# A first layer packed into six and a half K tiles, its half tile run beside a half tile of the third layer

**Profile.** The page is one execution under the profiler, slowest core; times in us unless marked ns, Lnnn a source line. Parts: engine busy times, 40 slices in busy tenths (PEclk is TensorE's granted clock), DMA queues, the critical chain, the costliest instruction groups (busy, mean ns, idle before and its releaser), DMA issues.

```text
span 1223.3 us, 17533 instructions
## 1 busy us (share of the span) xinstructions
PE 1182.7 (97%) x4054; PEld 762.6 (62%) x4054; DVE 1127.3 (92%) x1043; ACT 836.8 (68%) x1021; POOL 997.5 (82%) x643
## 2 busy tenths in 40 slices
PE   0699999999999999999999999999999999999999
PEld 0366666666666666666666666666666666666653
DVE  3699999999999999999999999999999999999960
ACT  2477766777776677777667777766777776677752
POOL 6688888888888888888888888888888888866640
PEclk9799999999999999999999999999999999999999
DMA  6886565576556556655655665565566556556200
GB/s 188 183 190 140 119 148 122 129 155 149 115 123 140 124 127 152 152 118 120 142 124 125 155 151 120 120 140 124 123 153 153 120 122 138 128 119 148 48 1 1
DMA packets 119953, 157.44 MB, mean 129 GB/s; under 512 B 82251, under 2 KB 88011, under 8 KB 111446
## 3 DMA queue, kind: packets, MB, share of 16 engines
q1 hardware_dynamic: 106694, 154.06, 54.3%
q0 software_dynamic: 10240, 2.64, 2.8%
q10 hardware_dynamic: 2960, 0.18, 0.2%
HBM read 152.93 MB, written 3.87 MB: 128 GB/s over the span
## 4 chain that ended last, share of the span: by engine, by line
PE 96%; DMA 1%; POOL 1%; issue 1%; ACT 0%; DVE 0%; ACTq 0%; SPq 0%; POOLq 0%
PE ps_layer L700 93%; PE self_ps L734 1%; POOL emb L396 1%; DMA x_rows<-emb 1%; PE h_straight L734 1%; PE h_turned L734 1%; PE ps_layer L734 1%; POOL z_lo L419 0%; ACTq L272 0%; DMA x_self<-x_rows 0%; DMA emb<-table,rows_all 0%; DMA bases_sb<-bases 0%; ACT h_turned L498 0%; ACT h_straight L491 0%; DVE z_pool L612 0%
## 5 line engine op out<-in xcount | busy, mean ns | idle before, releaser
L419 POOL TENSOR_TENSOR z_lo<-z_pool,z_hi 128x1024 fp32r<-128x1024 f32 x288 | 684.8, 2394 | 107.0 <-ACT z_hi L480 95.1
L700 PE MATMUL ps_layer<-z_nat,w_all 128*128 128x512 f32 (+1 forms) x1092 | 510.4, 597 | 32.0 <-DVE z_nat L612 32.0
L700 PE MATMUL ps_layer<-z_hi,w_hi 128*128 128x512 f32 (+1 forms) x958 | 469.6, 490 | 0.0
L700 PE MATMUL ps_layer<-z_hi,w_lo 128*128 128x512 f32 (+1 forms) x958 | 379.1, 396 | 0.0
L480 ACT ACTIVATE z_hi<-z_pool 128x1024 fp32r<-128x1024 f32 x288 | 303.4, 1053 | 81.7 <-DVE z_pool L612 70.1
L700 PEld LDWEIGHTS ps_layer<-z_nat,w_all 128*128 128x128 f32 (+1 forms) x1092 | 207.9, 191 | 210.1 <-issue 183.8
L396 POOL DMA_INDIRECT emb<-table,rows_now x290 | 276.7, 954 | 66.5 <-issue 59.4
L480 ACT ACTIVATE z_hi<-z_ps 128x1024 fp32r<-128x1024 f32 (+1 forms) x191 | 196.0, 1026 | 195.9 <-DVE z_ps L612 184.9
L700 PE MATMUL ps_layer<-z_lo,w_hi 128*128 128x512 f32 (+1 forms) x958 | 302.2, 396 | 6.4 <-POOL z_lo L419 6.4
L619 DVE TENSOR_TENSOR z_lo<-z_ps,z_hi 128x1024 fp32r<-128x1024 f32 (+1 forms) x191 | 233.7, 1224 | 5.0 <-ACT z_hi L480 5.0
L700 PEld LDWEIGHTS ps_layer<-z_hi,w_hi 128*128 128x128 f32 (+1 forms) x958 | 180.9, 189 | 88.3 <-issue 53.4
(11 more groups left out here) (49 smaller groups left out, 278.6 us busy)
## 6 DMA issues: line engine op xcount, KB each, us to landing
x_quad<-x_rows SPq DMA_DIRECT2D x256, 256.0 KB, 4.7
x_shift<-x_rows SPq DMA_DIRECT2D x288, 156.0 KB
x_quad<-x_rows SPq DMA_DIRECT2D x128, 128.0 KB
x_self<-x_rows SPq DMA_DIRECT2D x96, 78.0 KB
x_shift<-x_rows SPq DMA_DIRECT2D x96, 78.0 KB
emb<-table,rows_now POOLq DMA_INDIRECT x290
x_rows<-emb SPq DMA_DIRECT2D x153, 20.0 KB
w_all<-w SPq DMA_DIRECT2D x2, 1280.0 KB, 9.2
```

The costliest lines, as they stand in the source:

```text
L419: nc.gpsimd.tensor_tensor(part(z_lo, job, c, q), z_of(job, c, q), part(z_hi, job, c, q).bitcast(F32), ALU.subtract).then_inc(lo_made[PSPLI ...
L700: return nc.tensor.matmul(ps[bank][:], w[0:rows, at + t, :], v[0:rows, t, :], start=first and j is jobs[0] and t == 0, stop=last and j is ...
```

**Old kernel.**

- median of 3 runs: 1225.3 us (1224.51 to 1225.45)
- profiled execution, its span: 1225.15 us, 1223.3 us
- TensorE (PE) busy: 1182.7 us, 97%
- VectorE (DVE) busy: 1127.3 us, 92%
- GpSimd (POOL) busy: 997.5 us, 82%
- ScalarE (ACT) busy: 836.8 us, 68%
- TensorE in the chain that ended last: 96%
- granted TensorE clock, mean: 0.994

**Task.**

```python
B, F, D = (1024, 39, 16); HIDDEN = [128, 128, 128]
e = jnp.stack([tbl_f[ids[:, f]] for f in range(39)], axis=1)
h = e
for i, (W, b) in enumerate(zip(Ws, bs)):            # W0 (39*39, 128), W1 and W2 (39*64, 128)
    Wr = W.reshape(F, h.shape[1], 128)
    z = jnp.einsum('bfd,bgd->bfgd', e, h)
    cur = jax.nn.relu(jnp.einsum('bfgd,fgl->bld', z, Wr) + b[None, :, None])
    if i != 2: h, direct = cur[:, :64], cur[:, 64:]
    else: direct = cur
    outs.append(direct)
z = jnp.concatenate(outs, axis=1).sum(-1)
h = jnp.concatenate([z, dense_ctx], axis=1)
h = jnp.maximum(h @ W_top1 + b_top1, 0.0)
h = jnp.maximum(h @ W_top2 + b_top2, 0.0)
y = h @ W_top3
```

**Change tried.** Layer 0: the 780 pairs of fields are laid out anew. Six tiles are filled to 128 rows (the 11 spare rows of tiles 0 and 1 take pairs at distance 6, those of tiles 2 to 5 are zeroed once) and the seventh has 64 rows, in partitions 0 to 63. Layers 1 and 2: field 9 stands in two quarters of tile 9, so that straight tile 9 of layers 1 and 2 has weights in partitions 64 to 127 alone. TensorE then contracts the first layer's tile of 64 rows (bank 0) and the third layer's straight tile 9 (rows 64 to 127, bank 2) with two matmuls of K = 64, one behind the other, in all chunks but the last. For that job 8N2 comes first in layer 2. Besides: one of the two `r01` sums is moved from layer 1's products into layer 0's, ScalarE makes `h_turned` of layer 1 before layer 2's first split, GpSimd's gathers get four buffers in place of two and other places between its splits, and the row loads get some more, smaller DMAs.

```diff
-        self.parts = P0 if layer == 0 else P
+        self.parts = LEFT if layer == 0 and t0 == T0 - 1 else P
...
-        2: "0Q2 2N2 4N2 6Q2 8N2 10S2 12Q2 14Q2 16S2 18Q2"}
+        2: "8N2 0Q2 2N2 4Q2 6N2 10S2 12Q2 14Q2 16S2 18Q2"}
...
+SELF_LOADS = SPT + 1
+SHIFT_LOADS = (SPT + 1, SPT, SPT, 2)
+QUAD_LOADS = (QUADS, QUADS, QUADS + 1)
+QUAD_FIELDS = [list(range(0, 10)), list(range(10, 19)) + [9], list(range(19, 29)), list(range(29, 39))]
...
-        emb = [sb(f"emb{i}", [P, GATHERS * D]) for i in range(2)]
+        emb = [sb(f"emb{i}", [P, GATHERS * D]) for i in range(QS)]
...
# GpSimd
-            def gather_rows(c, q):
-                wait_apart(pool, x_stored, X_STORE * (c - 1))
+            def gather_rows(i, c, q):
+                wait_apart(pool, x_stored, X_STORE * (c - 2))
+                wait_apart(pool, emb_in[(q - 2) % QS], 16 * GATHERS * (i + (q - 2) // QS + 1))
...
                     split_lo(lo1[0], c, q)
+                    split_lo(lo1[1], c, q)
                     if more:
-                        gather(q + 3, 0, 1)
-                    split_lo(lo1[1], c, q)
+                        gather(q + 3, 1, 2)
                     split_lo(lo1[2], c, q)
                     if more:
-                        gather(q + 3, 1, 4)
+                        gather(q + 3, 2, 5)
                     split_lo(lo1[3], c, q)
                     if more:
-                        gather(q + 3, 4, 8)
-                    split_lo(lo2[0], c, q)
...
+                        gather(q + 3, 5, GATHERS)
+                    for j in lo2:
+                        split_lo(j, c, q)
...
# ScalarE
                     relu_h(1, jobs1[-1], c)
+                    relu_h_turned(1)
                     split_hi(splits2[0], c, q)
-                    relu_h_turned(1)
-                    split_hi(splits2[1], c, q)
...
# VectorE
+            nc.vector.memset(x_shift[P - R:P, 2:T0 - 1, :], 0.0).then_inc(shift_cleared, 1)
...
-                    layer(jobs1, c, q, wait1, {7: sum2_before, 8: sum01_before})
+                    layer(jobs1, c, q, wait1, {7: sum2_before})
                     if not (last and q == QS - 1):
-                        layer0(jobs0, c, q, c + 1)
+                        layer0(jobs0, c, q, c + 1, {2: sum01_before})
+                    else:
+                        sum01_before()
                     layer(jobs2, c, q, wait2)
...
# TensorE
+            def contract_side_by_side(left, j, c, q):
+                assert left.kind == j.kind == NAT and j.n == 2 and j.tx + j.n == TX and not j.turned
+                z_left, z, w2_at = z_nat[ring(left, c, q)], z_nat[ring(j, c, q)], W_AT[2] + j.t0
+                pe.wait_ge(z_made[NAT], count(left, c))
+                pe.wait_ge(ps_free[2], c + 1)
+                pe.wait_ge(z_made[NAT], count(j, c))
+                nc.tensor.matmul(ps[0][:], w_all[0:LEFT, left.t0, :], z_left[0:LEFT, 0, :], start=False, stop=True)
+                nc.tensor.matmul(ps[2][:], w_all[LEFT:P, w2_at + 1, :], z[LEFT:P, 1, :], start=True, stop=False)
+                nc.tensor.matmul(ps[2][:], w_all[:, w2_at, :], z[:, 0, :], start=False, stop=False
+                                 ).then_inc(z_used[NAT], 2)
...
-                        contract(jobs0, c, q, 0, c + 2)
+                        contract(jobs0[:-1], c, q, 0, c + 2, closes=False)
+                        contract_side_by_side(jobs0[-1], jobs2[0], c, q)
+                        contract(jobs2[1:], c, q, 2, opens=False)
...
-                    contract(jobs2, c, q, 2, c + 1)
+                        contract(jobs2, c, q, 2, c + 1)
```

More of the change, by code:

```diff
@@ L26 @@
 SPT = P // F
-P0 = SPT * F
+SPARE = P - SPT * F
+SELF0 = F - SPARE
+NEAR, FAR = 6, 13
+LEFT = 64
 T0 = -(-SHIFTS // SPT)
@@ L110, in sem @@
             return ctx.enter_context(nc.semaphore(name))
-        ids_all = sb("ids_all", [P, CHUNKS, GATHERS], I32)
         bases_sb = sb("bases_sb", [P, GATHERS], I32)
@@ L145, in cin_tower @@
         stage = x_quad[1][:].rearrange("p t (a l) -> p (t a) l", l=L)
-        w0_a, w0_b = stage[0:P0, 0:T0, :], stage[0:P0, T0:2 * T0, :]
+        w0_a, w0_b = stage[:, 0:T0, :], stage[:, T0:2 * T0, :]
         def w_of(j):
@@ L178, in cin_tower @@
         w_split_made = sem("w_split_made")
+        shift_cleared = sem("shift_cleared")
         rows_made = sem("rows_made")
         rows_copied = sem("rows_copied")
-        emb_in = [sem(f"emb_in{i}") for i in range(2)]
+        emb_in = [sem(f"emb_in{i}") for i in range(QS)]
         x_stored = sem("x_stored")
@@ L279, in _ @@
         def _(sp):
-            sp.dma_start(ids_all[:], ids).then_inc(ids_in, 16)
+            sp.dma_start(rows_all[:], ids).then_inc(ids_in, 16)
             sp.dma_start(bases_sb[:], bases).then_inc(ids_in, 16)
@@ L289, in emb_there @@
             def emb_there(i, q):
-                wait_apart(sp, emb_in[q % 2], 16 * GATHERS * (QS // 2 * i + q // 2 + 1))
+                wait_apart(sp, emb_in[q % QS], 16 * GATHERS * (i + q // QS + 1))
             def store_x(c, q):
-                store_rows(sp, c, q % 2, 0, F, range(FL))
-                store_rows(sp, c, q % 2, F, XROWS, range(WRAPS))
+                store_rows(sp, c, q % QS, 0, F, range(FL))
+                store_rows(sp, c, q % QS, F, XROWS, range(WRAPS))
             def load_self(c):
@@ L300, in load_self @@
                     sp.dma_start(x_self[rows], x_rows(0, [[1, F], [1, 1]], c)).then_inc(x_self_in, 16)
+                sp.dma_start(x_self[SPT * F:P], x_rows(SELF0, [[1, SPARE], [1, 1]], c)).then_inc(x_self_in, 16)
             def load_shift(c, g):
                 t, end = spans(SHIFT_ENDS)[g]
+                if end == T0:
+                    left = x_shift[:, T0 - 1, :]
+                    sp.dma_start(left[0:F], x_rows(FAR, [[1, F], [1, 1]], c)).then_inc(x_shift_in[g], 16)
+                    sp.dma_start(left[F:LEFT], x_rows(NEAR, [[1, LEFT - F], [1, 1]], c)).then_inc(x_shift_in[g], 16)
+                    return
                 for j in range(SPT):
@@ L307, in load_shift @@
                                  x_rows(j * T0 + t, [[1, F], [1, end - t]], c)).then_inc(x_shift_in[g], 16)
+                if t == 0:
+                    sp.dma_start(x_shift[SPT * F:P, 0:2, :],
+                                 x_rows(SELF0 - NEAR, [[1, SPARE], [2 * NEAR, 2], [1, 1]], c)).then_inc(x_shift_in[g], 16)
             def load_quad(c, q, g):
@@ L311, in load_quad @@
                 for k in range(QUADS):
-                    sp.dma_start(x_quad[q % 2][k * R:(k + 1) * R, t:end].rearrange("p t n -> p (t n)"),
-                                 x_rows(k * TX + t, [[0, R], [1, end - t]], c)).then_inc(x_quad_in[q % 2][g], 16)
+                    rows, fields = slice(k * R, (k + 1) * R), QUAD_FIELDS[k][t:end]
+                    n = len(fields) if fields[-1] > fields[0] else len(fields) - 1
+                    sp.dma_start(x_quad[q % 2][rows, t:t + n].rearrange("p t n -> p (t n)"),
+                                 x_rows(fields[0], [[0, R], [1, n]], c)).then_inc(x_quad_in[q % 2][g], 16)
+                    if n < len(fields):
+                        sp.dma_start(x_quad[q % 2][rows, end - 1], x_rows(fields[-1], [[0, R], [1, 1]], c)
+                                     ).then_inc(x_quad_in[q % 2][g], 16)
             def load_top():
@@ L332, in _ @@
             load_self(0)
+            sp.wait_ge(shift_cleared, 1)
             for g in shift_parts:
@@ L355, in body @@
                         emb_there(i, q + 2)
-                        store_x(c + 2, q)
+                        store_x(c + 2, q + 2)
                     for j in jobs0:
@@ L383, in add_bases @@
                 nc.gpsimd.tensor_tensor(
-                    rows_all[:, first:end], ids_all[:, first:end],
+                    rows_all[:, first:end], rows_all[:, first:end],
                     bases_sb[:].rearrange("p (o m) -> p o m", o=1).broadcast_to([P, end - first, GATHERS]),
                     ALU.add).then_inc(rows_made, 1)
-            def gather_rows(c, q):
-                wait_apart(pool, x_stored, X_STORE * (c - 1))
+            def gather_rows(i, c, q):
+                wait_apart(pool, x_stored, X_STORE * (c - 2))
+                wait_apart(pool, emb_in[(q - 2) % QS], 16 * GATHERS * (i + (q - 2) // QS + 1))
                 nc.gpsimd.tensor_copy(rows_now[q % 2][:], rows_all[:, bass.ds(c, 1), :].rearrange(
@@ L402, in gather @@
                 for m in range(first, end):
-                    gather_piece(rows_now[q % 2][:, m:m + 1], q % 2, m)
+                    gather_piece(rows_now[q % 2][:, m:m + 1], q % QS, m)
             add_bases(0, 3)
@@ L407, in _ @@
             for c in range(3):
-                if c == 2:
-                    wait_apart(pool, x_stored, X_STORE)
                 for m in range(GATHERS):
-                    gather_piece(rows_all[:, c, m:m + 1], c % 2, m)
+                    gather_piece(rows_all[:, c, m:m + 1], c, m)
                 if c == 0:
@@ L429, in body @@
                     if more:
```

(91 more changed lines are left out.)

**Outcome.** Run time went down by 1.4%.

The kernel after takes 1207.51 us (median of 4 runs, 1207.27 to 1208.39) where the kernel before took 1224.9 us beside it: 17.4 us less, a ratio of 0.986 with a 95% interval of 0.9845 to 0.9875. The profiled execution took 1207.64 us, its span 1205.5 us.

What follows compares the result with a forecast made beforehand. The prediction took TensorE to bound the steady chunks, with VectorE capping the gain within 0.4%. It took off 31 x 0.48 = 15 us, with the start about even and the end as before, giving 1210 us, range 1202 to 1220.

Steps and rivals of the forecast that it cites:

- TensorE bounds the steady chunks: Steady stretch: TensorE never idles and fills each 35.64 us chunk; the change takes one third-layer tile off it in 31 chunks.
- Two tiles in different rows run together: First-layer and third-layer half tiles: the pair costs about 1.17 us instead of 1.72, saving 0.55 us a chunk.
- VectorE, at 34.97 us a chunk, caps the gain: Steady chunks: VectorE's unchanged work of 34.97 us a chunk limits the saving, against 35.09 us needed by TensorE.
- the moved sum fills its hole: Before layer 2's first product: VectorE idles 0.66 us, and the sum moved in front of that fills it.
- The first split of layer 2 behind four ReLUs may come late: Layer 2's start: the low part may arrive just as TensorE wants it, so a little is taken off the saving.
- the forecast of 0.48 a chunk: Steady chunks: the saving counted after taking a little off 0.55 us, 31 x 0.48 = 15 us in all.
- The start gains from freer gathers about what added row loads cost: Start of the kernel: gain from freer gathers and cost of added row loads about cancel, no size given.
- The way to slower: Half tiles run in turn, saving nothing; two shape changes cost 0.3 us a chunk, 9 us, 1235 us; slower given 0.09.

**Why the prediction was right.**

The main cause of the gain is that TensorE, which sets the length of every chunk, contracts two half tiles of 64 rows at the same time: a chunk went from 35.64 to 35.18 us in 31 chunks. With both tiles contracted over all 128 rows, so that they had to run in turn, the kernel took 1221.08 us in place of 1207.51, with a chunk of 35.65 us. The second cause is a GpSimd wait at the start: with it alone put back the kernel took 1212.87 us. The two, 13.6 and 5.4 us, are 19.0, and the kernel gained 17.4, or 18.0 against the 1225.53 us that the kernel before took beside these runs. The difference was not isolated. Part of it lies in the second figure: the wait put back stops TensorE for 7.12 us, where it had stood for 5.69 in the kernel before. And the kernel after, being early, meets new short waits, here of VectorE for the first layer's rows and then of TensorE for VectorE's low part:

```profile
60.44 0.69 DVE L657 TENSOR_REDUCE sum<-r 128x512 f32 x1 [2.15 <-DMA x_shift<-x_rows]
```

```profile
63.44 0.74 PE L718 MATMUL ps_layer<-z_lo,w_hi 128*128 128x512 f32 x2 [1.20 <-DVE z_lo L634]
```

With the GpSimd wait put back these two waits are gone, though the rows come in the same, more numerous loads. So the number of loads alone does not make them.

Point by point:

- **TensorE bounds the steady chunks, so a tile taken off it shows in the time.** Right: it has no idle time in the stretch 540 to 680 us before and after.
- **Two tiles in different rows run together also in two passes, for 1.07 us, read from the perceptron's matmuls of 16 rows; 0.10 more behind them.** Right: the matmuls start 0.01 us apart and hold the array for 1.06, and the tile behind costs 0.10 more. What the sum left out is the gap of 0.09 ahead of the pair. So 0.47 a chunk was saved and not 0.55.
- **VectorE, at 34.97 us a chunk, caps the gain, and the moved sum fills its hole.** The first number was good (139.25/140 of 35.18 is 34.99), but the step is wrong twice. VectorE's need is below TensorE's 35.18, so it caps nothing yet, and the hole of 0.66 us was no loss that had to be filled, but VectorE waiting for a slower TensorE. With the sum put back among layer 1's products the kernel took 1207.8 us, the same.
- **The first split of layer 2 behind four ReLUs may come late.** It doesn't: TensorE waits for no low part in that stretch. With what was taken off for this and for VectorE, the forecast of 0.48 a chunk landed near 0.46 by luck: the real loss was the gap ahead of the pair.
- **The start gains from freer gathers about what added row loads cost.** This term, counted as nothing, was mis-sized: the start gained some 3.1 us (17.4 - 14.3), for the gathers' wait was worth up to 5.4 us and the new waits took only a part of it back. The profile of the kernel before named GpSimd's low part as what ended 6.4 us of TensorE's idle time, and the forecast passed over it. With 14.3 us from the chunks in place of 15, that gives the 2.5 us by which 1210 was too high.
- **The way to slower, the tiles one after the other and the change of shape paid for nothing, 1235 us.** It did not happen, but its price was about right: with one tile short and the other over all rows the kernel took 1233.79 us, the short shape costing some 0.4 us a chunk on top of two plain tiles.

**What to carry to other kernels.**

Two tiles of half the rows can share TensorE's time where they lie in different halves of the partitions (here they also wrote different banks; no run had them write one): that saved a whole tile of 0.86 us, less some 0.4 for leaving and re-entering the full shape, so a single pair behind full tiles keeps about half of what it hides. An idle gap on an engine that is not the limit is what the limit leaves it; subtract its work from the period before paying to fill it. And look at the largest single waits of the bounding engine near the start: one buffer wait in front of an unrelated instruction in the same queue was worth up to 5.4 us, beside a gain of 17.4.

**What the runs showed that was not expected.**

Leaving and re-entering the full shape costs some 0.4 us even with a single short tile and nothing beside it, in three places: 0.09 ahead, 0.19 within (two passes of 0.53, not 0.43) and 0.10 in the full tile behind, 0.38 in all. The forecast had counted on the last two, from a group of tiles of 16 rows, and could not tell whether the shape or the company of other tiles asks for them. The two float32 tiles of a pair don't run as tile after tile: both first passes start, then both second passes.

A wait at the start also cost some of TensorE's clock. The windows of 40 to 50 and 50 to 60 us (busy times of the engines, then the granted clock), before, after, and with GpSimd's old wait ahead of its gathers put back:

```profile
40.00:50.00 10.00, 5.34 (x8) 2.33 (x8) 9.79 (x11) 5.99 (x7) 3.37 (x4) 0.67 0.63 116
50.00:60.00 10.00, 8.88 (x26) 5.90 (x27) 5.89 (x7) 2.65 (x4) 9.07 (x7) 0.74 0.94 224
```

```profile
40.00:50.00 10.00, 8.33 (x21) 4.55 (x22) 9.92 (x10) 6.55 (x8) 8.07 (x7) 0.83 0.65 115
50.00:60.00 10.00, 9.63 (x37) 6.51 (x36) 7.79 (x7) 4.87 (x7) 8.96 (x7) 1.00 0.92 195
```

```profile
40.00:50.00 10.00, 5.49 (x8) 2.51 (x8) 9.94 (x10) 6.68 (x8) 1.88 (x4) 0.66 0.63 116
50.00:60.00 10.00, 6.65 (x17) 4.18 (x18) 4.02 (x4) 2.19 (x3) 9.65 (x6) 0.66 0.90 211
```

In 42 to 44 us all three have a granted clock of 0.50, the lower of its levels of 1.2 and 2.4 GHz, behind an idle time of 3.25 to 3.91 us that ended at 40 to 41 us. Between 46 and 50 us each comes back to 1.00. What the long wait adds is a second fall. Where TensorE stood idle for 5.69 and 7.12 us, the granted clock of 52 to 54 us is 0.50 again and the two matmuls behind the wait take 1.22 us; where it waited 0.73 us, it is 1.00 and the like two take 0.74. TensorE's busy time is 1168.7 us with the old wait and 1166.8 after, so some 1.9 of the 5.4 us go to slower matmuls and not to standing idle. The length of this one wait does not settle it: with the sum put back, a wait of 1.36 us at the same place was also followed by a granted clock of 0.50 (48 to 50 us) and by two matmuls of 1.21 us.
